# Normalising the last sequence's Q later, beside the feed-forward blocks

## What was changed

The Q features of tiles 48 to 63 go to `qscr` as they leave ScalarE, from four buffers of their own, without product, denominator or scaling, and GpSimd's products fall away. In feed-forward blocks 4 to 19, one tile a block, SyncE reads a tile back (`late_load`), VectorE does product and denominator in two halves (steps 0 and 1) and the scaling in place (step 3), and SyncE stores it again (`late_store`). The loads of W1's first rows go from SyncE's queue to ScalarE's, and `load_q(1)` is issued at NT + 14 in place of NT + 9.

```diff
-ON_POOL = range(TAIL, NT - 7, 2)
+LATE = 4
...
-        qr = [sb(f"qr{i}", k, D, BF16) for i, k in enumerate((168.25, 170.25, 136, 138))]
-        prod = [sb(f"prod{i}", k, D, F32) for i, k in enumerate((28, 160, 190.25))]
+        qr = [sb(f"qr{i}", k, D, BF16) for i, k in enumerate((168.25, 170.25, 136, 138, 140, 142))]
+        prod = sb("prod", 28, D, F32)
+        qx = sb("qx", 108, D, BF16)
+        px = sb("px", 110, 512, F32)
...
+            def late_den(k, hf):
+                a = slice(hf * 512, hf * 512 + 512)
+                if hf == 0:
+                    v.wait_ge(sem("ql"), 16 * k + 16)
...
+                v.tensor_tensor(out=px, in0=qx[:, a], in1=ksbc[:, a], op=ALU.mult).then_inc(sem("ld"), 1)
+                v.reduce_sum(out=den[0][:, 8 * hf:8 * hf + 8], in_=px.rearrange("p (h j) -> p h j", h=8),
+                             axis=AX)._wait_ge(sem("ld"), 6 * k + 2 * hf + 1).then_inc(sem("ld"), 1)
+            def late_norm(k):
...
+                v.tensor_tensor(out=d, in0=d, in1=qc, op=ALU.add)._wait_ge(
+                    sem("ld"), 6 * k + 4).then_inc(sem("ld"), 1)
+                v.reciprocal(out=i, in_=d)._wait_ge(sem("ld"), 6 * k + 5).then_inc(sem("ld"), 1)
+                v.scalar_tensor_tensor(out=heads, in0=heads, scalar=EPS_ATT,
+                                       in1=i.unsqueeze(2).to_broadcast([128, 16, 64]), op0=ALU.add,
+                                       op1=ALU.mult)._wait_ge(sem("ld"), 6 * k + 6).then_inc(sem("qz"), 1)
...
-                if t >= 18:
+                if 18 <= t < TAIL + 18:
                     q_den(t - 18)
...
-                if 1 <= g <= 2:
-                    q_den(NT - 3 + g)
-                    q_norm(NT - 3 + g)
                 if g < NG:
                     gelu_j(g)
+                if LATE <= j < LATE + 16 and i < 2:
+                    late_den(j - LATE, i)
+                if LATE <= j < LATE + 16 and i == 3:
+                    late_norm(j - LATE)
...
             def q_out(r):
-                    if r >= 2 and hf == 0:
+                    if 2 <= r < TAIL and hf == 0:
                         a.wait_ge(sem("qn"), r - 1)
+                    elif r >= TAIL + 4 and hf == 0:
+                        a.wait_ge(sem(f"qb{r % 4}"), 16 * ((r - 4 - TAIL) // 4 + 1))
...
+            def load_w1(i):
+                if i == 0:
+                    a.wait_ge(sem("gw1s"), 256)
+                if i == 3:
+                    a.wait_ge(sem("dsum"), TAIL)
+                a.wait_ge(sem("qmm"), 2 * min(48 + 4 * i, 58) + 2)
+                a.dma_start(out=w1[:, i * FF:i * FF + FF],
+                            in_=w1scr[:, i * FF:i * FF + FF]).then_inc(sem("w1l"), 16)
...
             def load_x2(m):
                 elif m >= 2:
-                    y.wait_ge(sem("q0"), 512)
-                    y.wait_ge(sem("q1"), 512)
+                    for b in range(4):
+                        y.wait_ge(sem(f"qb{b}"), 64)
...
-                if t == NT + 9:
+                if t == NT + 14:
                     load_q(1)
...
+                if LATE <= j < LATE + 16 and i == 4:
+                    late_store(j - LATE)
+                if LATE <= j + 1 < LATE + 16 and i == 7:
+                    late_load(j + 1 - LATE)
```

More of the change, by code:

```diff
@@ L102, in build_program @@
               for i in range(2)]
-        qr = [sb(f"qr{i}", k, D, BF16) for i, k in enumerate((168.25, 170.25, 136, 138))]
-        prod = [sb(f"prod{i}", k, D, F32) for i, k in enumerate((28, 160, 190.25))]
-        qn = [sb(f"qn{i}", k, D, BF16) for i, k in enumerate((174.25, 176.25, 140, 142))]
+        qr = [sb(f"qr{i}", k, D, BF16) for i, k in enumerate((168.25, 170.25, 136, 138, 140, 142))]
+        prod = sb("prod", 28, D, F32)
+        qn = [sb(f"qn{i}", 174.25 + 2 * i, D, BF16) for i in range(2)]
         bkb = sb("bkb", 178.25, D, F32)
@@ L188, in q_feat @@
         def q_feat(r):
[L189 to L197, removed]
+            return qr[r % 2 if r < TAIL else 2 + r % 4]
         def x_turned(t):
@@ L534, in ksum_eps, with q_den @@
                                 op1=ALU.add)._wait_ge(sem("qc"), 2 * s + 1).then_inc(sem("qc"), 1)
-            def q_product(r):
+            def q_den(r):
                 if r:
-                    v.wait_ge(sem("dsum"), r - 1 if r >= TAIL else r)
+                    v.wait_ge(sem("dsum"), r)
                 if r % 16 == 0:
                     v.wait_ge(sem("kso"), 2 * (r // 16) + 2)
-                if r == NT - 7:
-                    v.wait_ge(sem("mk"), BCORE)
-                v.tensor_tensor(out=q_prod(r), in0=q_feat(r), in1=ksbc, op=ALU.mult)._wait_ge(
+                v.tensor_tensor(out=prod, in0=q_feat(r), in1=ksbc, op=ALU.mult)._wait_ge(
                     sem("qe"), 2 * r + 2).then_inc(sem("prod"), 1)
[L547 to L552, removed]
                 if r >= 2:
                     v.wait_ge(sem("drec"), r - 1)
-                v.reduce_sum(out=den[r % 2], in_=q_prod(r).rearrange("p (h j) -> p h j", h=16), axis=AX)._wait_ge(
-                    *ready).then_inc(sem("dsum"), 1)
+                v.reduce_sum(out=den[r % 2], in_=prod.rearrange("p (h j) -> p h j", h=16),
+                             axis=AX)._wait_ge(sem("prod"), r + 1).then_inc(sem("dsum"), 1)
             def q_norm(r):
@@ L567, in q_norm @@
                 heads = "p (h j) -> p h j"
-                v.scalar_tensor_tensor(out=q_scaled(r).rearrange(heads, h=16),
+                v.scalar_tensor_tensor(out=qn[r % 2].rearrange(heads, h=16),
                                        in0=q_feat(r).rearrange(heads, h=16), scalar=EPS_ATT,
@@ L571, in q_norm @@
                                        op1=ALU.mult)._wait_ge(sem("drec"), r + 1).then_inc(sem("qn"), 1)
+            def late_den(k, hf):
+                a = slice(hf * 512, hf * 512 + 512)
+                if hf == 0:
+                    v.wait_ge(sem("ql"), 16 * k + 16)
+                    v.wait_ge(sem("kso"), 2 * BCORE)
+                    v.wait_ge(sem("qn" if k == 0 else "qz"), TAIL if k == 0 else k)
+                else:
+                    v.wait_ge(sem("ld"), 6 * k + 2)
+                v.tensor_tensor(out=px, in0=qx[:, a], in1=ksbc[:, a], op=ALU.mult).then_inc(sem("ld"), 1)
+                v.reduce_sum(out=den[0][:, 8 * hf:8 * hf + 8], in_=px.rearrange("p (h j) -> p h j", h=8),
+                             axis=AX)._wait_ge(sem("ld"), 6 * k + 2 * hf + 1).then_inc(sem("ld"), 1)
+            def late_norm(k):
+                d, i = den[0], rden[0]
+                if k == 0:
+                    v.wait_ge(sem("qc"), 2 * BCORE)
+                v.tensor_tensor(out=d, in0=d, in1=qc, op=ALU.add)._wait_ge(
+                    sem("ld"), 6 * k + 4).then_inc(sem("ld"), 1)
+                v.reciprocal(out=i, in_=d)._wait_ge(sem("ld"), 6 * k + 5).then_inc(sem("ld"), 1)
+                heads = qx.rearrange("p (h j) -> p h j", h=16)
+                v.scalar_tensor_tensor(out=heads, in0=heads, scalar=EPS_ATT,
+                                       in1=i.unsqueeze(2).to_broadcast([128, 16, 64]), op0=ALU.add,
+                                       op1=ALU.mult)._wait_ge(sem("ld"), 6 * k + 6).then_inc(sem("qz"), 1)
             def kv_mask(s):
@@ L727, in _ @@
             stats(4)
-            for t in range(1, NT + 16):
+            for t in range(1, NT + 12):
                 s, u = divmod(t, 16)
@@ L1038, in _ @@
                     q_out(t - 17)
+                if t - 17 in (48, 52, 56, 58):
+                    load_w1((48, 52, 56, 58).index(t - 17))
                 if 0 <= s < BCORE - 1 and u == 0:
@@ L1144, in y_rstd @@
                     sem("fr"), 7 * m + 6).then_inc(sem("fr"), 1)
[L1146 to L1153, removed]
             def cast_w1(n):
@@ L1184, in _ @@
             for t in range(NT, NT + 11):
-                if t - 18 in ON_POOL:
-                    q_product(t - 18)
                 if t == NT + 6:
@@ L1227, in q_store, with late_load, late_store @@
             def q_store(r):
-                y.wait_ge(sem("qn"), r + 1)
+                if r < TAIL:
+                    y.wait_ge(sem("qn"), r + 1)
+                else:
+                    y.wait_ge(sem("qe"), 2 * r + 2)
                 y.dma_start(out=qscr[r // 2, r % 2 * 128:r % 2 * 128 + 128, :],
-                            in_=q_scaled(r)).then_inc(sem(f"q{r % 2}"), 16)
+                            in_=qn[r % 2] if r < TAIL else q_feat(r)).then_inc(
+                                sem(f"q{r % 2}" if r < TAIL else f"qb{r % 4}"), 16)
+            def late_load(k):
+                r = TAIL + k
+                if k:
+                    y.wait_ge(sem("qs"), 16 * k)
+                else:
+                    y.wait_ge(sem("qmm"), 2 * NT)
+                    for b in range(4):
+                        y.wait_ge(sem(f"qb{b}"), 64)
+                y.dma_start(out=qx, in_=qscr[r // 2, r % 2 * 128:r % 2 * 128 + 128, :]).then_inc(sem("ql"), 16)
+            def late_store(k):
+                r = TAIL + k
```

(17 more changed lines are left out.)

## The computation

```python
Q, K, V = heads(ln(x), Wq, bq), heads(ln(x), Wk, bk), heads(ln(x), Wv, bv)
Qf, Kf = relu(Q * n @ P.T) + 1e-6, relu(K * n @ P.T) + 1e-6      # n = 64 ** -0.25
KV, Ksum = einsum('bhnf,bhnd->bhfd', Kf, V), Kf.sum(axis=2)
denom = einsum('bhnf,bhf->bhn', Qf, Ksum) + 1e-6
out = einsum('bhnf,bhfd->bhnd', Qf, KV) / denom[..., None]
x = x + layernorm(out @ Wo.T + bo)
h = fix(pwlin_gelu(fix(layernorm(x) @ w1 + b1)))   # fix: round to 1/256; w1 1024 x 4096
x = x + layernorm(fix(h @ w2 + b2))                # pwlin_gelu: 33 breakpoints, interpolated
```

## Where the time went without the edit

| what | value |
|---|---|
| time, median of 3 runs | 2787.61 us (2783.67 to 3114.45) |
| the profiled execution: time, span of the slowest core | 2787.31 us, 2785.8 us |
| spans of the 8 cores, their granted clock | 2775.2 to 2785.8 us, 0.994 to 0.996 |
| busy: PE, DVE, ACT, POOL | 2740.9 (98%), 2148.3 (77%), 1898.3 (68%), 501.0 (18%) us |
| chain that ended last: PE, DVE, DMA | 91%, 3%, 2% |

### Its profile

The page is one execution under the profiler, slowest core; times in us unless marked ns, Lnnn a source line. Parts: engine busy times, 40 slices in busy tenths (PEclk is TensorE's granted clock), DMA queues, the critical chain, the costliest instruction groups (busy, mean ns, idle before and its releaser), DMA issues.

```text
span 2785.8 us, 50132 instructions; the slowest of 8 cores (2775.2 to 2785.8 us)
## 1 busy us (share of the span) xinstructions
PE 2740.9 (98%) x17224; PEld 1661.8 (60%) x17224; DVE 2148.3 (77%) x2706; ACT 1898.3 (68%) x3095; POOL 501.0 (18%) x1101
## 2 busy tenths in 40 slices
PE   7999999999899999999999999999999999999998
PEld 4544444444366666666666666666666666666665
DVE  6767787776987787777887787778887787778877
ACT  2223333333678888878888888888888888888876
POOL 1122121120211112212111112211111112211111
PEclk8999999999999999999999999999999999999999
DMA  8667666565756566676666666566666665656664
GB/s 229 164 128 144 143 132 150 122 142 114 210 158 182 183 182 175 183 202 183 196 197 197 182 182 198 183 182 185 193 199 194 200 194 176 183 176 191 188 186 151
DMA packets 326615, 491.55 MB, mean 176 GB/s; under 512 B 208480, under 2 KB 208608, under 8 KB 325856
## 3 DMA queue, kind: packets, MB, share of 16 engines
q1 hardware_dynamic: 316064, 469.47, 58.3%
q0 software_dynamic: 10304, 18.88, 4.5%
HBM read 400.19 MB, written 71.30 MB: 169 GB/s over the span
## 4 chain that ended last, share of the span: by engine, by line
PE 91%; DVE 3%; DMA 2%; SPq 1%; issue 1%; ACT 1%; POOL 0%; ACTq 0%; DVEq 0%; POOLq 0%
PE bk L376 30%; PE bk L394 30%; PE bk L356 8%; PE bk L259 8%; PE bk L280 8%; PE bk L291 6%; PE bk L308 1%; DMA w2r<-w2scr 1%; SPq L1244 1%; DMA wkf<-wk_n 1%; DVE prod L544 0%; PE bk L343 0%; DMA mscr<-mst 0%; DVE den L555 0%; DMA xr<-xin 0%
## 5 line engine op out<-in xcount | busy, mean ns | idle before, releaser
L376 PE MATMUL bk<-xnF,w 128*128 128x256 bf16 x8192 | 936.1, 273 | 3.2 <-DMA xnF<-xn 1.8
L394 PE MATMUL bk<-w2r,yb 128*128 128x512 bf16 x4096 | 925.9, 379 | 2.2 <-DMA w2r<-w2scr 1.9
L376 PEld LDWEIGHTS bk<-xnF,w 128*128 128x128 bf16 x8192 | 801.3, 98 | 151.2 <-issue 5.1
L976 ACT ACTIVATE kbuf<-bk,b1s 128x256 int32<-128x256 f32 x1024 | 425.1, 470 | 352.5 <-PE bk L376 352.4
L394 PEld LDWEIGHTS bk<-w2r,yb 128*128 128x128 bf16 x4096 | 400.4, 98 | 439.1 <-issue 4.3
L639 DVE TENSOR_TENSOR y1b<-y1b,y0b 128x1024 f32<-128x1024 f32 x256 | 312.8, 1222 | 244.6 <-ACT y1b L995 240.6
L644 DVE TENSOR_TENSOR jbi<-jbi,y1b 128x1024 f32<-128x1024 int32 x256 | 313.6, 1225 | 8.7
L648 DVE SCALAR_TENSOR_TENSOR jbi<-jbi,y0b 128x1024 f32<-128x1024 f32 x256 | 313.2, 1223 | 6.6
L987 ACT ACTIVATE segb<-kbuf,cst 128x1024 int32<-128x1024 int32 x256 | 294.8, 1151 | 7.3
L995 ACT ACTIVATE y1b<-segb,cst 128x1024 f32<-128x1024 int32 x256 | 290.7, 1136 | 1.1 <-DVE jbi L644 1.1
L993 ACT ACTIVATE y0b<-segb 128x1024 f32<-128x1024 int32 x256 | 269.7, 1053 | 4.1
(11 more groups left out here) (108 smaller groups left out, 2359.7 us busy)
## 6 DMA issues: line engine op xcount, KB each, us to landing
w2r<-w2scr SPq DMA_DIRECT2D x512, 512.0 KB, 5.0
xr<-xin SPq DMA_DIRECT2D x128, 512.0 KB, 7.8
yout<-rr SPq DMA_DIRECT2D x63, 512.0 KB, 3.3
qscr<-qn SPq DMA_DIRECT2D x64, 256.0 KB, 6.3
w2scr<-w_d POOLq DMA_DIRECT2D x32, 256.0 KB, 6.6
mscr<-mst SPq DMA_DIRECT2D x32, 256.0 KB, 6.2
msb<-mscr SPq DMA_DIRECT2D x16, 512.0 KB, 7.9
wkf<-wk_n SPq DMA_DIRECT2D x4, 1024.0 KB, 13.3
```

The lines of the kernel that those rows point to most:

```text
L376: ins = pe.matmul(HB[a][:, sub * 256:sub * 256 + 256], lhsT=w1[:, d * FF + fc * 128:d * FF + fc * 128 + 128], rhs=xnF[j % 2][:, d, :], sta ...
L394: ins = pe.matmul(ACC[n], lhsT=yb[q % 3][:, f * 256 + s2 * 128:f * 256 + s2 * 128 + 128], rhs=w2r[pr % 6][:, (f % 2) * D + hf * 512:(f % 2 ...
L976: ins = a.activation(out=kbuf[g % 2][:, o:o + 256], in_=HB[h][:, sub * 256:sub * 256 + 256], func=AF.Identity, scale=256.0, bias=b1s[:, fc ...
```

## Measured

The edit hardly moved the run time (-0.16%).

| | before | after |
|---|---|---|
| time, median | 2786.57 us of 16 runs | 2782.12 us of 16 runs |
| lowest | 2783.53 us | 2777.39 us |
| the profiled execution: time, span of the slowest core | 2787.31, 2785.8 us | 2781.51, 2779.6 us |
| spans of the 8 cores in it | 2775.2 to 2785.8 us | 2766.1 to 2779.6 us |
| from the start of the last K-V accumulation to that of the first W1 matmul, by core | 73.3 to 76.3, mean 75.0 us | 63.5 to 63.6 us |

The ratio of after to before is 0.9984, 95% interval 0.9976 to 0.9992: 0.16% faster, some 4.5 us. Ratios here leave out executions in which one half of the chip ran at a lower clock, and cores of such a half are not read, so a median can lie above what its ratio says.

What follows compares the result with a forecast made beforehand. TensorE, its matmuls busy for 98% of the span, was taken to bound the kernel. 2787.6 us, less 8.6 us between the passes, plus 1 us in the blocks, gave 2780 us, range 2770 to 2791.

Steps and rivals of the forecast that it cites:

- TensorE's gaps between the passes go, because VectorE's work and SyncE's queue held them open: Between the passes: gaps of 4.55, 1.35, 1.97 us and slow matmuls, 10.5 us in all; 8 to 9 us go.
- Some 3 us about 717 us are touched little: About 717 us, outside the 10.5 us counted: some 3 us more of TensorE loss, expected to stay nearly as it was.
- Behind the gap the matmuls were slow, and that goes too: Behind the first gap: 16 matmuls took 6.18 us, the next 16 took 3.62; these 2.6 us were to go mostly.
- Of the 68 us that VectorE takes on in blocks 4 to 19, 1 us shows: Blocks 4 to 19: moved VectorE work, 4.3 us a tile, fits its idle 14 us a block; 1 us shows.
- The extra transfers, half a megabyte a block, cost nothing: Blocks 4 to 19: reading Q back and storing it again, half a megabyte a block, was put at nothing.
- VectorE's GELU chain has no room, 2813 us: In blocks 4 to 19: GELU chain lacks room, half of 68 us shows, time 2813 us; no separate chance given.

## Review

### Why the prediction was near, by two terms that were both too small

The kernel became 0.16% faster (ratio 0.9984, interval 0.9976 to 0.9992; 2782.12 us). The prediction was 2780 us, 2770 to 2791: a gain of 8 to 9 us between the passes less 1 us lost in the blocks. The main cause is as it said, the normalisation of the last sequence's Q taken off VectorE while that Q is projected: with this alone the stretch between the passes fell from 75.0 to 65.1 us, with the whole change to 63.6. But about 7 us of some 11 were given back in the blocks, where it forecast 1. That the sum came out within some 2 us is luck in part: the gain and the loss were both put too low.

- "TensorE's gaps between the passes go, because VectorE's work and SyncE's queue held them open." Right, and larger. The stretch from the last K-V accumulation to the first W1 matmul fell from 75.0 us (mean of the cores) to 63.6 us on every core: 11.4 us. With Q's normalisation moved, but W1's loads left on SyncE's queue and block 1's Q loaded at its old place, it was 65.1 us; with those two queue moves alone, and Q normalised where it was, 70 to 73 us. So VectorE's work was the main holder, through ScalarE, which waited 13.1 us for scaled Q (core 5, 690 to 760 us) before it could empty and refill TensorE's banks; the late store of the combined matrix was the second. The two overlap, so their gains do not add.
- "Some 3 us about 717 us are touched little." Wrong: the gaps between 690 and 720 us, 3.4 us on core 5 with the one of 2.34 us the longest, are all gone. They hung mostly on the same VectorE work: with the queue moves alone the 2.34 us were left on every core, with the normalisation alone moved none over 0.6 us was left before 740 us. That is most of why the gain was larger than forecast: TensorE's idle time from 690 to 830 us on core 5 fell from 11.5 to 1.4 us. What is left is the gap of 1.35 us ahead of the fourth W1 step, which was to go and stayed.
- "Behind the gap the matmuls were slow, and that goes too." Right: before, TensorE stood 4.55 us for ScalarE, and the 16 matmuls behind it took 6.18 us; the granted clock of core 5 was 0.96 over 760 to 830 us, a mean in which part of the stretch was at 1.2 GHz. After, the gap is gone and the clock is 1.00 on core 5, 2.4 GHz throughout.
- "Of the 68 us that VectorE takes on in blocks 4 to 19, 1 us shows." Right as to VectorE, which took on 65 us there: with its pieces alone the time was 0.9959 of before, and with no late work at all 0.9959. On core 5 it was then busy for 844 of 998 us.
- "The extra transfers, half a megabyte a block, cost nothing." This is the step that failed. Without any late work the kernel took 0.9959 of the time before, with it 0.9984: 0.0025, 7 us. As VectorE's work alone cost nothing, the loss comes with the transfers: alone they cost 1.8 us of the mean core's span, and together with VectorE's work 3.9 us. The prediction looked at VectorE's idle time and not at the second resource that the moved work needs. Transfers already came late at times, up to 3.7 us a core before: the second transpose of the next block's input is issued behind a transposed read of a block's Q that held SyncE for 5.2 us at the median (core 5, before); in one block of after that read held it for 6.86 us, and the input landed 0.88 us late. The metric is the slowest core, so it did not take a loss on all: the longest blocks stretch went from 1993.7 to 2000.4 us while the shortest went from 1987.4 to 1988.5.
- The rival, "VectorE's GELU chain has no room, 2813 us", did not come: in blocks 4 to 19 TensorE waited for transfers and, on four of the eight cores, once for ScalarE, 0.4 to 1.0 us; it waited for a VectorE GELU result only at the very end of the kernel, 0.3 us before and after.

What stays open is how the loss comes about. By ratio, the transfers alone (0.9971, 0.9960 to 0.9982) are clear neither of no late work (0.9959, 0.9946 to 0.9972) nor of both (0.9984, 0.9976 to 0.9992); the mean spans set them between the two. Why the transfers cost more with VectorE's work beside them was not tried. That it is not VectorE's wait for the tile is shown: with the reads and stores issued from ScalarE's queue this wait fell from 27 to 58 us a core to 4 or less, and the ratio was 0.9995. That the transposed read is held longer was seen going with the loss, on two cores also after the last late store, and was not tried by itself.

On the queue the Trainium skill bears, DMA: Bandwidth & Descriptors, section "Issuing engines are not separate DMA queues": transfers started by different engines run on the same 16 DMA engines and interleave there. The runs fit this: moved from SyncE's to ScalarE's queue, the same bytes still cost (0.9995 against 0.9984).

### What to carry to other kernels

Work moved off a busy stretch must be priced on every resource it takes along; idle time of the engine that does it says nothing of the transfers that feed it. Where the slowest core decides, read the waits of all cores: the mean loss here was 4.9 us and the deciding one 6.7. A loss of this size is taken from many executions: with the same late work TensorE's waits for transfers over the cores came to 48 us in one profile and, in that of the kernel with the old queues, to 19. A stretch in which TensorE's gaps name ScalarE may be held by VectorE one step further back, so follow the waits of the engine that is named.

### What the runs showed of the hardware that was not expected

- Of two neighbouring cores (0 and 1, 2 and 3, 4 and 5, 6 and 7) the one that came later to its first W1 matmul, counted from its own first instruction, had the longer blocks: in all 30 pairs of the eight profiled executions with a mean granted clock above 0.99 on both cores. Of two cores that are not neighbours it was so in 119 of 172 cases. The cores' profiles have no common start, so which of a pair was really ahead is not shown. In after, core 0 came there at 754.2 us and took 2000.4 us, core 1 at 752.1 and took 1989.9; in the kernel with no late work 0.4 us between cores 3 and 2 went with 1993.2 against 1987.7 us. The loss fell on the later cores: 1991.7 us on the mean before and 1998.9 after, against 1988.4 and 1991.0 for the earlier ones. The Trainium skill, HBM Reference, section "Specifications (TRN2)", says that the two cores of a domain share its bandwidth. A tie within pairs fits that; that the later core pays is in these runs alone, at 189 to 199 GB/s a core in blocks 4 to 19.
- A transposed read of 256 x 1024 bf16 holds the queue that issues it for most of its flight: 5.2 us of 8.1 to landing at the median on core 5 before, and up to 9.3 us in a kernel without the late work. The two longest holds of blocks 4 to 19 (8.35 and 7.83 us on core 5 before, 7.96 and 8.79 us on core 0 after) each came some 2 us after the first load of the next sequence's combined matrix was issued.
- GpSimd's work in blocks 4 to 19 on core 5 went from 180.0 us (444 instructions) to 234.4 (448) with nothing added to it. By core it was 182 to 184 us with the late transfers alone, 194 to 199 with VectorE's late pieces alone, 218 to 244 with both (after), and 191 to 198 with both and the transfers issued from ScalarE's queue.
